# Score products over 64 rows with two heads side by side, keys and queries held per layer parity, one exp per two banks

### What does this kernel compute?

```python
def _L0_attn_ref(x, Wq, Wk, Wv, Wo):
    ...
    attn = jnp.einsum('bhqd,bhkd->bhqk', q, k) * scale
    ...
    attn = attn + slopes[None, :, None, None] * rel[None, None, :, :]
    attn = jax.nn.softmax(attn, axis=-1)
    out = jnp.einsum('bhqk,bhkd->bhqd', attn, v)
    out = out.transpose(0, 2, 1, 3).reshape(b, s, H * HD)
    return out @ Wo

def _L0_ffn_ref(x, ...):
    h = _rms(x, n1_w)
    ...
    q = _rms(heads(wq), qn_w)
    k = _rms(heads(wk), kn_w)
    v = heads(wv)
    scores = jnp.einsum('bhqd,bhkd->bhqk', q, k) * HD ** (-0.5)
    causal = jnp.tril(jnp.ones((T, T), bool))
    scores = jnp.where(causal[None, None], scores, -jnp.inf)
    attn = jax.nn.softmax(scores, axis=-1)
    ao = jnp.einsum('bhqk,bhkd->bhqd', attn, v).transpose(0, 2, 1, 3).reshape(B, T, C) @ wo.T
    ao = ao.at[:, :, :M].set(0.0)
    x = x + ao
    ...
    moe = wts[:, 0:1] * o0 + wts[:, 1:2] * o1 + wts[:, 2:3] * o2 + wts[:, 3:4] * o3
    moe = moe.reshape(B, T, C).at[:, :, :M].set(0.0)
    return x + moe

x = L0_attn_x
x = x + 0.5 * _L0_ffn_ref(_layernorm(x, axis=-1), ...)
x = x + _L0_attn_ref(_layernorm(x, axis=-1), ...)
x = x + 0.5 * _L0_ffn_ref(_layernorm(x, axis=-1), ...)
```

### What does the change do?

Each score product contracts only the 64 rows of its head: the matmuls of an even head (partitions 0 to 63) and of the odd head beside it (64 to 127) are issued one behind the other, into two neighbouring PSUM banks. The keys need no zeros, so KS replaces KZ at half its size, and QS and KS each hold two layers, by the parity of the layer; a stack waits for the layer two back and not for the one before. A `max` or `score` step takes two neighbouring banks of the ring; the maxima are reduced in two instructions, one for each bank, and the exp is one instruction over both. The masks of layer 0 and 2 are written before the products. The scheduler gets new durations, a rule for pairs of banks, and another URGENCY table.

```diff
@@ -138,7 +138,8 @@
 OUT_CHUNKS = [(l, c) for l in range(LAYERS) for c in range(len(DONE[l]))]
 PREP_CHUNKS = [(l, c) for l in range(LAYERS) for c in range(len(PREP[l]))]
 EXPS_COLS = 4 * BANK
-RING = 6
+SUMS = 2
+RING = 8 - SUMS
 
@@ -167,16 +168,15 @@
     return out
 
 
-def heads_at_once(n):
-
-    return min(4, BANK // (n * P))
+def heads_at_once(width):
+
+    return 4 if 2 * width <= BANK else 2
 
 
 def score_steps(l, u, g, kt):
 
     n = next(p[2] for p in pieces(l, u) if p[0] == kt)
-    many = heads_at_once(n)
-    many = many if 4 % many == 0 else 1
+    many = heads_at_once(n * P)
     return [("score", l, u, g, kt, j, many) for j in range(0, 4, many)]
 
 
@@ -202,17 +202,18 @@
 def max_steps(l, u, g):
     a0, na, k0, nk, _ = UNITS[l][u]
     out = []
-    for j in range(4):
-        for a in range(a0, a0 + na):
-            end = (k0 + nk) * P if not is_ffn(l) else (position(l, a) // 2 + 1) * 2 * P
-            for lo in range(k0 * P, end, BANK):
-                out.append(("max", l, u, g, j, a, lo, min(lo + BANK, end)))
+    for a in range(a0, a0 + na):
+        end = (k0 + nk) * P if not is_ffn(l) else (position(l, a) // 2 + 1) * 2 * P
+        for lo in range(k0 * P, end, BANK):
+            hi = min(lo + BANK, end)
+            many = heads_at_once(hi - lo)
+            out += [("max", l, u, g, j, many, a, lo, hi) for j in range(0, 4, many)]
     return out
 
 
 def two_banks(l, u):
 
-    return any(s[6] >= BANK and s[6] != UNITS[l][u][2] * P for s in max_steps(l, u, 0))
+    return any(s[7] >= BANK and s[7] != UNITS[l][u][2] * P for s in max_steps(l, u, 0))
 
 
@@ -228,6 +229,11 @@
 def chunks_over(l, tiles):
 
     return [c for c, chunk in enumerate(PREP[l]) if meet(chunk, tiles)]
+
+
+def stack_parts(l, c):
+
+    return 6 if l >= 2 and c == 0 else 4
 
 
@@ -247,53 +253,73 @@
-LOADS = ["x0", "vectors", "w_early"] + [f"x{c}" for c in range(1, len(PREP[0]))] + ["heads", "keys0", "keys1", "rows0",
-         "rows1", "w_late"]
...
+LAYER_LOADS = [["keys00", "keys01", "rows00", "rows01"], ["keys10", "keys11", "rows10", "rows11"], []]
+LOADS = (["x0", "vectors", "w_early"] + [f"x{c}" for c in range(1, len(PREP[0]))] + ["heads"] + LAYER_LOADS[0] + ["w_late"]
+         + LAYER_LOADS[1])
...
-           'p_store': -3.2,
...
-           'max': -2.2,
...
-           'stack': -1.2,
...
+URGENCY = {'m_up': 5.3,
...
+           'p_store': 126.2,
...
+           'evac': 229.1,
...
+           'max': -2.3,
...
+           'stack': 260.5,
...
-RELUCTANCE = 3.0
-DMA_US = 2.2
+RELUCTANCE = 47.9
+SPLIT_MAX, SPLIT_EXP = True, False
+
...
+BANKS_OF = {"max": 2, "score": 2}
...
@@ -331,17 +362,19 @@
         a0, na, k0, nk, part = UNITS[l][u]
         two = SEQ[i - 2] if i >= 2 else None
         maxes = max_steps(l, u, g)
-        maxed = [("v", s) for s in maxes]
+        maxed = [("v", s) for s in maxes] + [("v", half(s)) for s in maxes if SPLIT_MAX]
         for s in maxes:
-            _, _, _, _, j, a, lo, hi = s
+            _, _, _, _, j, many, a, lo, hi = s
             n = hi - lo
             ps = {("d", ("stack", l, c)) for c in chunks_over(l, (position(l, a), 1)) + chunks_over(l, (lo // P, n // P))}
-            ps = sorted(ps) + [("v", ("zero", e)) for e in range(2)] + [("d", ("load", f"{k}{e}")) for e in range(2) for k in ("keys", "rows")]
+            ps = sorted(ps) + [("d", ("load", n)) for n in LAYER_LOADS[l]]
             if part == 1:
                 ps.append(("d", ("turn", l, u - 1, g)))
             tail = is_ffn(l) and hi == (position(l, a) // 2 + 1) * 2 * P
-            step(s, ("t", 0.015 + n / 2400 + 0.07 * tail, ps),
-                 ("v", 0.07 + n / 960, [("g", ("split",) + two)] if two else []))
+            step(s, ("t", PAIR_US * many / 2 + many / 2 * n / 2400 + 0.3 * tail, ps),
+                 ("v", 0.09 + (many / 2 if SPLIT_MAX else many) * n / 960, [("g", ("split",) + two)] if two else []))
+            if SPLIT_MAX:
+                step(half(s), ("v", 0.09 + many / 2 * n / 960, [("t", s)]))
         split = ("split", l, u, g)
         pre = [("v", 0.1, maxed)] if two_banks(l, u) or part is not None else []
         step(split, *pre, ("g", 1.15, maxed + [("t", ("turn",) + SEQ[i - 1])] * (i > 0)))
@@ -353,17 +386,20 @@
             w = n * P
             old = exps_old[l, u, g, kt]
             for s in score_steps(l, u, g, kt):
-                step(s, ("t", 0.015 + s[6] * max(w, 64) / 2400, [("d", ("turn", l, u, g)), score_chain]),
-                     ("s", 0.06 + s[6] * w / 1180, [("t", ("values",) + old)] if old else []))
+                step(s, ("t", PAIR_US * s[6] / 2 + s[6] / 2 * max(w, 64) / 2400, [("d", ("turn", l, u, g)), score_chain]),
+                     ("s", 0.085 + (s[6] / 2 if SPLIT_EXP else s[6]) * w / 1200, [("t", ("values",) + old)] if old else []))
+                if SPLIT_EXP:
+                    step(half(s), ("s", 0.085 + s[6] / 2 * w / 1200, [("t", s)]))
                 score_chain = ("t", s)
-            exps = [("s", s) for s in score_steps(l, u, g, kt)]
+            exps = [("s", s) for s in score_steps(l, u, g, kt)] + [("s", half(s)) for s in score_steps(l, u, g, kt) if SPLIT_EXP]
             if diagonal(l, kt) is not None and lo <= diagonal(l, kt) < a0 + na:
                 step(("diag", l, u, g, kt), ("g", 0.6, exps))
                 exps = exps + [("g", ("diag", l, u, g, kt))]
             v = ("values", l, u, g, kt)
             ready = [("s", ("p_v", l, c)) for c in chunks_over(l, (kt, 1))]
-            free = [("s", ("evac",) + two)] if two else []
-            step(v, ("t", 0.04 + 0.92 * w / BANK, exps + ready + free + [value_chain, ("v", ("ones",))]))
+            one = SEQ[i - SUMS] if i >= SUMS else None
+            free = [("s", ("evac",) + one)] if one else []
+            step(v, ("t", 0.17 + 0.86 * w / BANK, exps + ready + free + [value_chain, ("v", ("ones",))]))
             value_chain = ("t", v)
         step(("evac", l, u, g), ("s", 0.1 + 0.45 * na / 4, [value_chain] + ([("t", ("out",) + two)] if two else [])))
@@ -411,8 +447,8 @@
             step(("p_split", l, c, w, 2), ("s", 0.1 + 0.42 * fq[w], [("g", ("p_split", l, c, w, 1))]))
             step(("p_split", l, c, w, 3), ("g", 0.1 + 1.0 * fq[w], [("s", ("p_split", l, c, w, 2))]))
             step(("p_store", l, c, w), ("d", ISSUE_US * 3, [("g", ("p_split", l, c, w, 3))]))
-        free = [("t", s) for s in last_scores(l - 1, len(UNITS[l - 1]) - 1, G - 1)] if l else []
-        step(("stack", l, c), ("d", ISSUE_US * (6 if l and c == 0 else 4),
+        free = [("t", s) for s in last_scores(l - 2, len(UNITS[l - 2]) - 1, G - 1)] if l >= 2 else []
+        step(("stack", l, c), ("d", ISSUE_US * stack_parts(l, c),
                                [("d", ("p_store", l, c, w)) for w in range(2)] + free))
 
@@ -522,13 +558,25 @@
     order = {e: [] for e in "tsvgd"}
     free_at = dict.fromkeys("tsvgd", 0.0)
     banks, bank, before, last = list(range(RING)), {}, {}, {}
+
+    def room(name):
+
+        if name[0] not in RING_KINDS:
+            return []
+        if BANKS_OF.get(name[0], 1) == 1:
+            return min(([n] for n in banks), key=lambda own: (own[0] - 1 in banks) + (own[0] + 1 in banks), default=None)
+        if half(name) in inside:
+            return banks[:2] if len(banks) > 1 else None
+        return min(([n, n + 1] for n in banks if n + 1 in banks),
+                   key=lambda own: (own[0] - 1 in banks) + (own[1] + 1 in banks), default=None)
+
     running, start, now, table = [], {}, 0.0, None
     for op in ops:
         if not open_[op]:
             ready[op[0]].append(op)
     while True:
         for e in "tsvgd":
@@ -537,9 +585,13 @@
             table = TABLE.get(op[1][0], table) if e == "s" else table
             ready[e].remove(op)
             if e == "t" and op[1][0] in RING_KINDS:
-                n = banks.pop(0)
-                bank[op[1]], before[op[1]] = n, last.get(n)
-                last[n] = op[1]
+                own = room(op[1])
+                banks = [n for n in banks if n not in own]
+                bank[op[1]] = own
+                before[op[1]] = list(dict.fromkeys(last[n] for n in own if n in last))
+                last.update(dict.fromkeys(own, op[1]))
+                if half(op[1]) in inside:
+                    last[own[1]] = half(op[1])
             order[e].append(op[1])
             start[op] = now
@@ -606,8 +661,8 @@
         headsum = sb("headsum", [P, H], FP32)
 
 
-        QS = sb("QS", [P, H // 2, S], BF16)
-        KZ = sb("KZ", [P, 2, H // 2, S], BF16)
+        QS = sb("QS", [P, 2, H // 2, S], BF16)
+        KS = sb("KS", [P, 2, H // 2, S], BF16)
 
         VW = HD + 1
@@ -691,7 +746,22 @@
             return max(nth[e, s] for s in steps)
 
         def ring_bank(s, width=BANK):
-            return PS[:, (2 + ring[s]) * BANK:(2 + ring[s]) * BANK + width]
+            at = (2 + ring[s][0]) * BANK
+            return PS[:, at:at + width]
+
+        def ring_half(s, e, many, width):
+
```

(167 more changed lines are left out.)

47 lines of the change are left out of this document (5 added, 42 removed).

### What did one profiled run look like?

The page is one execution under the profiler, slowest core; times in us unless marked ns, Lnnn a source line. Parts: engine busy times, 40 slices in busy tenths (PEclk is TensorE's granted clock), DMA queues, the critical chain, the costliest instruction groups (busy, mean ns, idle before and its releaser), DMA issues.

```text
span 670.3 us, 14468 instructions; the slowest of 8 cores (660.0 to 670.3 us)
## 1 busy us (share of the span) xinstructions
PE 567.2 (85%) x4616; PEld 305.6 (46%) x4616; DVE 461.9 (69%) x1124; ACT 390.1 (58%) x719; POOL 141.1 (21%) x375
## 2 busy tenths in 40 slices
PE   2769759999999991889699999999996399899765
PEld 1644325555565650444233334445452155466544
DVE  6329739979879522899588989899751397585343
ACT  1316436586696880367467777667796067458621
POOL 6225312211214301112000100012141134221010
PEclk9999969999999996899899999999998589899969
DMA  8341410000001114030300000000023402000000
GB/s 140 140 115 47 135 37 2 4 2 1 3 2 50 49 24 101 3 96 7 90 2 2 3 2 2 4 3 2 3 64 64 102 18 61 16 5 2 9 1 8
DMA packets 36560, 23.84 MB, mean 36 GB/s; under 512 B 5400, under 2 KB 35336, under 8 KB 36360
## 3 DMA queue, kind: packets, MB, share of 16 engines
q1 hardware_dynamic: 36488, 22.92, 14.2%
HBM read 13.58 MB, written 8.91 MB: 34 GB/s over the span
## 4 chain that ended last, share of the span: by engine, by line
PE 70%; DMA 12%; DVE 6%; SPq 5%; issue 4%; ACT 2%; POOL 1%; POOLq 0%; DVEq 0%; ACTq 0%
PE PS L792 18%; PE PS L772 18%; PE PS L749 16%; PE PS L895 8%; DMA QS<-scratch_parts 7%; DVE NM L1042 3%; PE PS L727 2%; DMA W<-weights 2%; PE PS L904 2%; SPq L1419 2%; PE PS L752 1%; DMA QS<-CTS 1%; PE PS L761 1%; PE PS L835 1%; DMA scratch_parts<-PARTS 1%
## 5 line engine op out<-in xcount | busy, mean ns | idle before, releaser
L1042 DVE TENSOR_REDUCE NM<-PS 128x1 f32<-128x512 f32 (+1 forms) x544 | 313.5, 633 | 82.3 <-PE PS L752 44.0
L922 ACT ACTIVATE EXPS<-PS 128x512 f32<-128x512 f32 x496 | 270.7, 602 | 117.6 <-PE PS L772 114.9
L749 PE MATMUL PS<-KZ,QS 128*128 128x512 bf16 (+1 forms) x544 | 182.7, 378 | 43.4 <-DMA QS<-scratch_parts 27.6
L772 PE MATMUL PS<-QS,KZ 128*128 128x256 bf16 (+2 forms) x992 | 193.8, 278 | 15.9 <-DMA QS<-CTS 12.8
L792 PE MATMUL PS<-EXPS,V 128*32 128x256 f32 (+2 forms) x1984 | 156.3, 392 | 0.8 <-ACT EXPS L922 0.7
L772 PEld LDWEIGHTS PS<-QS,KZ 128*128 128x128 bf16 x992 | 76.9, 99 | 128.2 <-issue 89.9
L749 PEld LDWEIGHTS PS<-KZ,QS 128*128 128x128 bf16 x544 | 54.3, 101 | 94.6 <-issue 34.6
L895 PE MATMUL PS<-HID,W 128*128 128x256 f32 x228 | 61.7, 415 | 5.2 <-ACT HID L1007 5.0
L792 PEld LDWEIGHTS PS<-EXPS,V 128*32 128x32 f32 x1984 | 40.7, 109 | 54.4 <-issue 31.2
L1317 POOL CAST CT<-NM 128x8 bf16<-128x8 f32 (+2 forms) x44 | 8.5, 193 | 245.6 <-DVE NM L1053 124.8
L1303 POOL TENSOR_SCALAR_AFFINE_SELECT EXPS<-EXPS 128x512 f32<-128x512 f32 x48 | 30.3, 635 | 109.0 <-ACT EXPS L922 90.8
(11 more groups left out here) (116 smaller groups left out, 465.2 us busy)
## 6 DMA issues: line engine op xcount, KB each, us to landing
KZ<-scratch_parts SPq DMA_DIRECT2D x16, 192.0 KB
scratch_parts<-PARTS SPq DMA_DIRECT2D x15, 192.0 KB, 2.2
QS<-scratch_parts SPq DMA_DIRECT2D x14, 192.0 KB
scratch_parts<-PARTS SPq DMA_DIRECT2D x18, 128.0 KB, 2.3
W<-weights SPq DMA_DIRECT2D x1, 2050.0 KB, 15.4
QS<-query_rows SPq DMA_DIRECT2D x6, 256.0 KB, 10.7
KZ<-scratch_parts SPq DMA_DIRECT2D x4, 384.0 KB
scratch_parts<-PARTS SPq DMA_DIRECT2D x3, 384.0 KB, 2.7
```

What stands on the lines that cost most here:

```text
L749: last = pe.matmul(to[:, 0:hi - lo], QS[:, h // 2, a * P:(a + 1) * P], KZ[:, h % 2, h // 2, lo:hi], start=True, stop=not tail)
L772: last = pe.matmul(to[:, k * n * P:(k + 1) * n * P], KZ[:, h % 2, h // 2, kt * P:(kt + 1) * P], QS[:, h // 2, lo * P:(lo + n) * P], start= ...
L922: act.activation(exps(l, u, g, kt)[:, j:j + many, :], ring_bank(s, many * n).rearrange("p (j n) -> p j n", j=many), ACT.Exp).then_inc(sm[" ...
L1042: dve.tensor_reduce(NM[:, i % 2, (lo - k0 * P) // BANK, a - a0, j:j + 1], ring_bank(s, hi - lo), AXX, ALU.max, negate=True).then_inc(sm["v ...
```

### How fast was the old version?

| | |
|---|---|
| time, median of 3 runs (lowest to highest) | 672.21 us (671.81 to 675.46) |
| profiled execution, span of its slowest core (core 7) | 670.3 us |
| spans of the 8 cores in it | 660.0 to 670.3 us |
| PE busy | 567.2 us (85%), 4616 matmuls |
| DVE busy | 461.9 us (69%), 1124 instructions |
| ACT busy | 390.1 us (58%), 719 instructions |
| POOL busy | 141.1 us (21%), 375 instructions |
| chain that ended last | PE 70%, DMA 12%, DVE 6%, SP's queue 5%, issue 4% |

### What happened to the run time?

The edit cost 3.5% of the run time.

The changed kernel takes 698.08 us (median of 4 runs, 694.03 to 703.57) beside 673.84 us of the kernel before (671.81 to 678.06) on the same chip: a ratio of 1.035 (95% interval 1.028 to 1.042), slower. The prediction was 600 us, with a range of 565 to 635.

The account below looks back on a forecast made before the run. TensorE was taken to bound the kernel wherever attention runs. Gains of 10 + 20 + 20 + 14 + 6 + 6 = 76 us, less a few for the ring, gave 672 - 72 = 600 us, range 565 to 635.

Parts of the forecast that it names:

- The matmuls of the two passes cost about half, so some 30 us leave TensorE in each stretch of 130 us: Score passes, 120 to 250 and 340 to 470 us: side-by-side 64-row products halve matmul cost, about 30 us off TensorE each.
- VectorE's and ScalarE's work is the next floor: Layer 1 shrinks to about 120 us on VectorE (10 gained), layer 0 to about 110 on ScalarE (20 gained).
- With two layers held by parity the stacks land earlier: 20 and 14 us: Layer changes: stacks land under the previous layer's work, gaining 20 us before layer 1 and 14 before layer 2.
- The opening and layer 2's attention each lose 6 us: Opening attention drops KZ zeroing and half its product time, 6 us; layer 2's attention gains some 6 more.
- A few us lost to the ring, which holds three pairs in place of six banks: PSUM ring: holding three pairs instead of six banks costs a few us, taking the gain from 76 to 72.
- The named way to a slower kernel, at 680 us: Matmul pairs do not overlap and TensorE waits for VectorE and ScalarE, eating earlier stacks' gain; about 680 us; slower at 0.04.
- my estimate of 0.15: Layer 0, ScalarE: merging two exps into one removes perhaps 0.15 us of each pair.

### Why was the prediction wrong?

The prediction was 600 us, a gain of 72; the kernel became 24 us slower (673.8 to 698.1 us, ratio 1.035, 1.028 to 1.042). The main cause is that products over 64 rows return only about a quarter of the TensorE time that they save (28 of 102 us), while what was built around them costs nearly twice as much as that (52 us).

The chain of medians from one kernel to the other, one part of the change at a time:

| kernel | us | step |
|---|---|---|
| before | 674 | |
| + two layers held by parity, single banks, 128 rows, the old order | 679 | +5 |
| + the new table and durations | 695 | +16 |
| + two banks for each step | 726 | +31 |
| + 64-row products side by side = the changed kernel | 698 | -28 |

The sizes hold for this sequence; in another one they would differ, as the scheduler makes the order anew each time. The +31 for two banks in each step is a balance of some 86 us more within the layers and 51 us less at the changes of layer, for in the 695 us kernel layer 1 began 33 us after layer 0's last scores, and in the 726 us kernel 0.5 us. The runs with 128 rows sum the scores of two heads and scale the exp's argument by 0, which leaves the instructions and their sizes as they are.

**"The matmuls of the two passes cost about half, so some 30 us leave TensorE in each stretch of 130 us": right as to the products, wrong as to TensorE.** The overlap is real: busy time of the two passes fell from 376.5 to 215.9 us, and the column time on TensorE by 102 us (501 to 399). Only 28 us of it reached the end (726 to 698). Three things took the rest, none of which the sum had. Where products over 128 rows in the same pairs of banks are put beside the changed kernel, they are 27 us of lower clock, 20 us of changes and 24 us of idle time.

- *The granted clock.* It fell from about 0.935 to 0.864, and 142 us of TensorE's busy time lie at half clock, from 36: 53 us lost, 27 of them against 128-row products in the same pairs. Products over 64 rows can bring it down without any waiting. With them one at a time, both in partitions 0 to 63, the kernel took 920.8 us with a clock near 0.70; with the same order and columns over 128 rows it took 725.8 us with a clock near 0.925. In stretches of 95 and 50 us of kernels with 64-row products TensorE was busy for 90% and 98% of the time and was granted 0.50 of its clock, where 97% busy with 128-row products had 1.00. Yet the same two kernels had stretches at 1.00 with 64-row products for half of TensorE's busy time (35 of 71 us, 22 of 42), so the rows alone do not fix the clock of a stretch. The Trainium skill, page "TensorE: Matmul & The Clock Gate", section "What's actually happening", has the clock follow how busy TensorE has been. The kernel before agrees: around its first change of layer TensorE was busy for 3.6 of 16.8 us at a clock of 0.50. Those two stretches do not, if busy is taken as time with a matmul running. In the changed kernel, whose products are side by side, TensorE idled for some 53 of the 195 us at half clock; how much of the fall there comes of the rows and how much of the waits is not shown.
- *Changes of form.* A matmul of 512 columns takes 216 ns to the next start among its like and about 320 ns where the next has another number of rows. The changed kernel has 780 changes of form, from 498, for the 64-row products stand between masks, transposes and experts over 128 rows: 20 us. When the max pass alone of the kernel before was put on 64 rows, with everything else as it was, changes rose to 1278 and the time to 766.5 us. The Trainium skill, page "TensorEngine Tiling (Array Packing)", section "Key Properties", says that a change of tiling mode drains TensorE; the trace agrees, with 0.10 us for each.
- *Waiting.* TensorE's idle time rose from 87.5 to 141.4 us although the 33 us went that it idled at the two changes of layer. Ahead of the products 54 us are now waits for VectorE's reductions and ScalarE's exp (26.7, 13.5, 10.6 and 3.3 us), from 3 us. One view of the changed kernel's timeline in layer 1 (start us, us, engine, line, form, count [idle before, releaser]):

```profile
359.75 4.26 DVE L1116 TENSOR_REDUCE NM<-PS 128x1 f32<-128x512 f32 x7
...
361.17 0.61 PE L826 MATMUL PS<-KS,QS 64*128 64x512 bf16 x2 [0.59 <-DVE NM L1116]
...
362.36 0.61 PE L826 MATMUL PS<-KS,QS 64*128 64x512 bf16 x2 [0.59 <-DVE NM L1116]
```

Each pair waits 0.59 us for the reductions that free its banks, at half clock; VectorE is full, and no score products are there for ScalarE to work on (it is busy for 1.5 of 8 us around this place).

**"VectorE's and ScalarE's work is the next floor": wrong.** Layer 1 should have shrunk until VectorE was full. It grew from 240 to 269 us with VectorE busy for 208.5 of 268 us. Only locally, as in the view above, does VectorE set the pace. A floor of busy time is reached only if the order keeps that engine fed. The two banks of a step cost 31 us and the new order 16, measured by putting each back. With a seventh bank in the ring the changed kernel took 680.8 us, 2.5% less: the waits for VectorE and ScalarE ahead of the products fell by 10 us and the loss to the lower clock by 18, but a wait for a DMA rose by 18, and the idle time stayed the same.

**"With two layers held by parity the stacks land earlier: 20 and 14 us": right as a mechanism, and larger.** The step between the last scores of layer 0 and the first products of layer 1 went from 23.3 to 0.5 us, and layer 2 begins 15 us before layer 1's last scores instead of 20 us after them. The 57 us are overbalanced by +20, +29 and +34 us within the three layers; part of that is work that the overlap moved into them. The room for two layers does not bring the early start by itself: with the same buffers, 128 rows and one bank for each step the gap before layer 1 was 33 us, and with a seventh bank in the changed kernel 24.

**"The opening and layer 2's attention each lose 6 us": not borne out.** The time to the first product of layer 0 rose from 43.1 to 48.3 us, with a granted clock of 0.74 there in place of 1.00. Layer 2's score work grew by 34 us, of which 15 lie beside the end of layer 1.

**"A few us lost to the ring, which holds three pairs in place of six banks": undersized.** The sum had 4 us for it; the pairs of banks cost 31. The named way to a slower kernel, at 680 us, had two parts. That the products do not overlap is refuted by the trace; that pairs of banks make TensorE wait for VectorE and ScalarE, and eat what the earlier stacks give, is what happened. That its 680 us lie nearer to the measured 698 is partly luck, as half of its reason was wrong.

### What carries over to other kernels?

In this kernel products over half of the rows paid only where they stood together: count the changes of form in TensorE's order (0.10 us each here) and look at the granted clock with such products in flight before booking the halved time. When one engine's work is cut, the next engine's busy time is only a bound; ask which buffers and which order would keep it fed, and price a step that takes two buffers at once as a loss of its own. An early start of the next stage is worth booking by the gap that the chain of waits shows, but the order that gives it has a price too: here the new one, without the pairs, cost 16 us in all.

### What did the runs show that I had not expected?

- With TensorE busy for 86 of 95 us, over half of that on 64-row products mostly one by one, the granted clock was 0.50, while a stretch busy for 48.6 of 50 us with 128-row products had 1.00. Over whole runs, one bank for each step and 64 rows had clocks near 0.80 and took 789 us, and with 128 rows near 0.93 and 695 us. What sets the clock of a single stretch with 64-row products stays open, as some had 1.00.
- Two 64-row products on partitions 0 to 63 and 64 to 127 mostly start 3 to 6 ns apart and take the time of one; two on the same partitions start 215 ns apart for 512 columns.
- A single exp over two banks (1024 columns) takes 1027 ns, two over one bank 2 x 602: 0.18 us saved for each pair, near my estimate of 0.15. What that is worth at the end was not measured by itself.
